# An audio tower with routed experts: the slot table of a group from mask products and eight transfers in place of sixteen scatters

**Profile.** How to read it: one execution, slowest core, us unless ns; L and a number is a source line. 1 busy time by engine, 2 the same in 40 slices (tenths; PEclk the granted TensorE clock), 3 DMA queues, 4 the chain that set the end, 5 groups by cost and what they waited for, 6 DMA issues and landing times.

```text
span 1597.0 us, 31261 instructions
## 1 busy us (share of the span) xinstructions
PE 1469.8 (92%) x9498; PEld 1428.3 (89%) x9498; DVE 1114.7 (70%) x3155; ACT 952.3 (60%) x2067; POOL 1167.1 (73%) x945
## 2 busy tenths in 40 slices
PE   5899999899992079999999999999999999999996
PEld 4898888799982079999999999999999999999996
DVE  3699999888986057666666676766666766766664
ACT  1577777667773046666566566665665666656653
POOL 1127777677776558878887888888888888887885
PEclk8999999999996589999999999999999999999998
DMA  1356666445433034544445445444454454444443
GB/s 40 96 140 124 124 148 126 87 78 92 88 81 75 1 88 94 104 103 93 104 96 102 103 94 104 103 92 105 97 101 103 93 103 104 95 102 100 97 104 48
DMA packets 171943, 152.94 MB, mean 96 GB/s; under 512 B 56722, under 2 KB 148753, under 8 KB 171778
## 3 DMA queue, kind: packets, MB, share of 16 engines
q0 software_dynamic: 61184, 63.62, 25.1%
q1 hardware_dynamic: 110594, 87.34, 21.1%
HBM read 56.90 MB, written 57.79 MB: 72 GB/s over the span
## 4 chain that ended last, share of the span: by engine, by line
PE 64%; issue 0%; DMA 0%; POOL 0%; SPq 0%; DVE 0%; ACT 0%; POOLq 0%
PE ps_hid L1264 30%; PE ps_y L1275 20%; PE ps_y L1277 9%; PE ps_xT L1249 4%; POOL out L1163 0%; DMA xrow<-normalized_tokens,tab 0%; DMA tab<-slot_table 0%; SPq L1132 0%; SPq L1129 0%; DVE xmain_lo L1207 0%; SPq L1137 0%; ACT xmain_hi L1172 0%; DVE xrest_lo L1208 0%; SPq L1127 0%; DVE yrow L1236 0%
## 5 line engine op out<-in xcount | busy, mean ns | idle before, releaser
L1163 POOL DMA_INDIRECT out<-yrow,tab x276 | 435.3, 1577 | 124.5 <-issue 100.9
L1275 PE MATMUL ps_y<-wout,hid_hi 128*128 128x384 f32 x1656 | 483.4, 362 | 0.0
L1151 POOL DMA_INDIRECT xrow<-normalized_tokens,tab x276 | 387.0, 1402 | 95.7 <-issue 67.4
L1228 DVE SCALAR_TENSOR_TENSOR hid_lo<-ps_hid,hid_hi 128x384 fp32r<-128x384 f32 x552 | 307.9, 558 | 197.4 <-ACT hid_hi L1193 197.4
L1277 PE MATMUL ps_y<-wout,hid_lo 128*128 128x192 f32 x1656 | 414.6, 250 | 0.0
L1193 ACT ACTIVATE hid_hi<-ps_hid 128x384 fp32r<-128x384 f32 x552 | 271.4, 492 | 221.7 <-PE ps_hid L1264 221.6
L1277 PEld LDWEIGHTS ps_y<-wout,hid_lo 128*128 128x128 f32 x1656 | 316.4, 191 | 0.0
L967 POOL DMA_INDIRECT slot_table<-entry,idx x256 | 255.9, 1000 | 81.3 <-issue 76.6
L1275 PEld LDWEIGHTS ps_y<-wout,hid_hi 128*128 128x128 f32 x1656 | 311.1, 188 | 0.0
L1201 ACT ACTIVATE yrow<-ps_y,tab 128x192 f32<-128x192 f32 x276 | 116.2, 421 | 160.3 <-PE ps_y L1277 159.0
L1264 PE MATMUL ps_hid<-xmain_hi,wmain_hi 128*128 128x384 f32 x552 | 187.6, 340 | 2.1 <-DVE xrest_lo L1208 2.1
(11 more groups left out here) (253 smaller groups left out, 2883.1 us busy)
## 6 DMA issues: line engine op xcount, KB each, us to landing
wrest<-wi_rest_all SPq DMA_DIRECT2D x92, 384.0 KB, 3.1
out<-h SPq DMA_DIRECT2D x64, 192.0 KB, 4.7
normalized_tokens<-xn SPq DMA_DIRECT2D x64, 192.0 KB
p<-in_x SPq DMA_DIRECT2D x127, 64.0 KB
wo_all<-in_L_ffn_wo SPq DMA_DIRECT2D x8, 576.0 KB
xrow<-normalized_tokens,tab POOLq DMA_INDIRECT x276, 3.3
out<-yrow,tab POOLq DMA_INDIRECT x276, 3.6
normalized_tokens<-xn SPq DMA_DIRECT2D x64, 64.0 KB
```

The lines of the kernel that those rows point to most:

```text
L1151: pool.indirect_dma_start(xrow[:, b % 3, j, :], None, xs_dram, bass.IndirectOffsetOnAxis(ap=tab[:, b % 4, j, 0:1].bitcast(I32), axis=0), b ...
L1163: pool.indirect_dma_start(out, bass.IndirectOffsetOnAxis(ap=tab[:, b % 4, j, 0:1].bitcast(I32), axis=0), yrow[:, b % 2, j, :], None, bound ...
L1228: dve.scalar_tensor_tensor(hid[1][:, f, :], ps_h[:, f % 3, 0:TB], 0.0, hid[0][:, f, :].bitcast(F32), ALU.max, ALU.subtract).then_inc(h_lo, 1)
L1275: pe.matmul(ps_y[:, j, 0:2 * D], slots_f[0], wout[:, b % 2, f, :, :].rearrange("p h d -> p (h d)"), start=(f == 0), stop=False)
```

**Timings so far.**

| | us |
|---|---|
| median of 3 runs | 1599.35 |
| the profiled execution, timed | 1598.69 |
| its span in the profile | 1597.0 |
| TensorE busy in the span | 1469.8 |
| VectorE busy | 1114.7 |
| ScalarE busy | 952.3 |
| GpSimd busy | 1167.1 |
| the 256 table scatters on GpSimd, busy | 255.9 |

**Reference program.**

```python
patches = _unfold_patches(x)
h = jnp.einsum('bpk,ek->bpe', jnp.einsum('bpd,kd->bpk', patches, W1), W2) + b2
h = h + attn(layernorm(h))            # softmax over 255 tokens + 8 memory rows
xg = layernorm(h).reshape(G, S, D)    # G = 16, S = 1020, C = 318
probs = jax.nn.softmax(jnp.einsum('gsd,de->gse', xg, w_router), axis=-1)
gate, idx = jax.lax.top_k(probs, 2)
mask = jax.nn.one_hot(jnp.swapaxes(idx, 1, 2).reshape(G, 2 * S), E, dtype=jnp.int32)
prio = jnp.cumsum(mask, axis=1) * mask - 1      # place of a choice in its expert's list
dispatch = jax.nn.one_hot(prio_se, C)           # places from C on are dropped
expert_in = jnp.einsum('gsec,gsd->egcd', dispatch, xg)
expert_out = relu(expert_in @ wi) @ wo
h = h + jnp.einsum('gsec,egcd->gsd', dispatch * gate_se[..., None], expert_out)
```

**Patch.**

`dispatch` and `entries` go. A group and expert has 320 slots, held as 16 runs of 20; 8 experts with 16 runs make 128 rows. VectorE makes for each of the 16 columns of choices a mask over the 128 rows (`is_run`) and one over the 20 places in a run (`is_low`). GpSimd multiplies `is_low` with five bf16 values (lane, tile number, and the gate in three parts). TensorE sums 16 products of 128 x 128 with 128 x 100, which gives the whole table of the group in PSUM. VectorE turns it into entries (slots that nobody took point to spare rows behind the tokens), and SP writes it, one transfer of 320 rows for each expert, at a row that it loads into a register. A later group's write covers the unused end of an earlier one's. The other edits (constants, waits, spare rows, a start fill of the eight rows of spare numbers) serve this.

```diff
+RUN = 20
+RUNS = 16
+NV = 5
+SPAN = RUN * RUNS
+TABLE_AT = 2 * DZ
+SPARE = 2 * TB
...
+                sp.wait_ge(routing.consts, NCONSTS)
+                for e in range(E):
+                    sp.dma_start(routing.junk[RUNS * e:RUNS * e + RUNS, :], routing.junk_once[:]).then_inc(filled, 16)
...
+            g = routed(t, 14)
+            if g is not None:
+                if g == 0:
+                    sp.wait_ge(filled, 16 * (5 + E))
+                routing.write(sp, g)
...
-            sending = [(g, t - (SPG * g + 12)) for g in range(G) if 0 <= t - (SPG * g + 12) < 4]
-            for g, quarter in sending:
-                if g == 0 and quarter == 0:
-                    pool.wait_ge(filled, 48)
-                routing.dispatch(pool, g, range(4 * quarter, 4 * quarter + 2))
...
-            for g, quarter in sending:
-                routing.dispatch(pool, g, range(4 * quarter + 2, 4 * quarter + 4))
-        for i in range(2):
-            pool.wait_ge(routing.sent[i], G // 2 * 256)
+            g = routed(t, 11)
+            if g is not None:
+                routing.contents(pool, g)
...
-                routing.entries(dve, g)
+                routing.homes(dve, g)
+            g = routed(t, 13)
+            if g is not None:
+                dve.wait_ge(filled, 16 * (5 + E))
+                routing.decode(dve, g, ps_h[:, TABLE_AT:TABLE_AT + NV * RUN])
...
+            g = routed(t, 13)
+            if g is not None:
+                pe.wait_ge(h_ready, min(t + 1, B))
+                routing.collect(pe, g, ps_h[:, TABLE_AT:TABLE_AT + NV * RUN])
...
-    def dispatch(self, pool, g, entries):
-
-        pool.wait_ge(self.idx_ready, g + 1)
-        for i in entries:
-            pool.indirect_dma_start(self.tab_dram, bass.IndirectOffsetOnAxis(ap=self.idx[:, g % 2, i:i + 1], axis=0),
-                                    self.entry[:, g % 2, i // TPG, i % TPG, :], None,
-                                    bounds_check=E * ECAP - 1, oob_is_err=False).then_inc(self.sent[g % 2], 16)
+    def homes(self, dve, g):
+
+        h = g
+
+        def step(i, ins, go_on=False):
+            ins.then_inc(self.home_steps, 1)
+            if not go_on:
+                dve.wait_ge(self.home_steps, 11 * h + i)
+
+        dve.wait_ge(self.exp_done, g + 1)
+        wait(dve, self.filed_ready, h)
+        wait(dve, self.collected, h)
+        wait(dve, self.written, 16 * E * (h - 1))
+        step(1, dve.tensor_reduce(self.tokens[:], self.expo[:, :, 0:E], AX.X, ALU.add), True)
+        step(2, dve.tensor_tensor(self.over[:], self.spread(self.sel[:], RUNS - 1),
+                                  self.steps20[:].unsqueeze(1).to_broadcast([128, 16, RUNS - 1]), ALU.is_ge))
+        step(3, dve.reciprocal(self.gates[:, 0:TPG], self.tokens[:]), True)
+        step(4, dve.tensor_reduce(self.run[:], self.over[:], AX.X, ALU.add), True)
+        step(5, dve.scalar_tensor_tensor(self.home[:], self.chosen[:].rearrange("p k t -> p (k t)"), float(RUNS),
+                                         self.away[:].rearrange("p k t -> p (k t)"), ALU.mult, ALU.add))
+        step(6, dve.tensor_tensor(self.gates[:, TPG:16], self.expo[:, :, E], self.gates[:, 0:TPG], ALU.mult), True)
+        step(7, dve.tensor_tensor(self.home[:], self.home[:], self.run[:], ALU.add), True)
+        step(8, dve.tensor_tensor(self.base_i[:, g % 2, :], self.base[0:1, :], self.taken[0:1, :], ALU.subtract), True)
+        step(9, dve.scalar_tensor_tensor(self.low[:], self.run[:], -float(RUN), self.sel[:], ALU.mult, ALU.add))
+        dve.sem_inc(self.homes_ready, 1)
+        step(10, dve.scalar_tensor_tensor(self.slot[:], self.sel[:], float(C), self.home[:], ALU.is_lt, ALU.mult), True)
+        step(11, dve.tensor_tensor(self.is_low[:], self.lows[:].unsqueeze(1).to_broadcast([128, 16, RUN]),
+                                   self.spread(self.low[:], RUN), ALU.is_equal))
+        dve.tensor_tensor(self.is_run[:], self.counter[:].unsqueeze(1).to_broadcast([128, 16, 128]),
+                          self.spread(self.slot[:], 128), ALU.is_equal).then_inc(self.masks_made, 1)
+        dve.sem_inc(self.route, STEPS - 22)
+
+    def contents(self, pool, g):
+
+        h = g
+
+        def step(i, ins):
+            ins.then_inc(self.part_steps, 1)
+            pool.wait_ge(self.part_steps, 5 * h + i)
+
+        pool.wait_ge(self.homes_ready, h + 1)
+        wait(pool, self.collected, h)
+        tiles = self.tile_no[:, g * TPG:(g + 1) * TPG].unsqueeze(1).to_broadcast([128, 2, TPG])
+        pool.tensor_copy(self.vals[:, :, 1].rearrange("p (k t) -> p k t", k=2), tiles).then_inc(self.part_steps, 1)
+        step(2, pool.tensor_copy(self.vals[:, :, 2], self.gates[:]))
+        step(3, pool.tensor_tensor(self.gleft[:], self.gates[:], self.vals[:, :, 2], ALU.subtract))
+        step(4, pool.tensor_copy(self.vals[:, :, 3], self.gleft[:]))
+        step(5, pool.tensor_tensor(self.vals[:, :, 4], self.gleft[:], self.vals[:, :, 3], ALU.subtract))
+        pool.wait_ge(self.home_steps, 11 * (h + 1))
+        pool.tensor_tensor(self.filed[:], self.is_low[:].unsqueeze(2).to_broadcast([128, 16, NV, RUN]),
+                           self.spread(self.vals[:], RUN), ALU.mult).then_inc(self.filed_ready, 1)
+
+    def collect(self, pe, g, bank):
+
+        h = g
+        pe.wait_ge(self.masks_made, h + 1)
+        pe.wait_ge(self.filed_ready, h + 1)
+        wait(pe, self.table_ready, h)
+        for i in range(16):
+            ins = pe.matmul(bank, self.is_run[:, i, :], self.filed[:, i, :, :].rearrange("p v l -> p (v l)"),
+                            start=(i == 0), stop=(i == 15))
+        ins.then_inc(self.collected, 1)
+
+    def decode(self, dve, g, bank):
+
+        h = g
+
+        def step(i, ins, go_on=False):
+            ins.then_inc(self.decode_steps, 1)
+            if not go_on:
+                dve.wait_ge(self.decode_steps, 3 * h + i)
+
+        dve.wait_ge(self.collected, h + 1)
+        lane, tile, shares = bank[:, 0:RUN], bank[:, RUN:2 * RUN], bank[:, 2 * RUN:NV * RUN]
+        step(1, dve.tensor_copy(self.whom[:], lane), True)
+        step(2, dve.scalar_tensor_tensor(self.empty[:], tile, 0.0, self.junk[:], ALU.is_equal, ALU.mult))
+        dve.tensor_reduce(self.table[:, g % 2, :, 1], shares.rearrange("p (v l) -> p l v", v=3), AX.X, ALU.add)
+        step(3, dve.scalar_tensor_tensor(self.whom[:], tile, 128.0, self.whom[:], ALU.mult, ALU.add))
+        dve.scalar_tensor_tensor(self.table[:, g % 2, :, 0].bitcast(I32), self.whom[:], float(B * 256), self.empty[:], ALU.add,
+                                 ALU.add).then_inc(self.table_ready, 1)
+
+    def write(self, sp, g):
+
+        h = g
+        sp.wait_ge(self.table_ready, h + 1)
+        wait(sp, self.written, 16 * E * h)
+        for e in range(E):
+            row = sp.value_load(self.base_i[0:1, g % 2, e:e + 1], min_val=0, max_val=(E - 1) * ECAP + G * C)
+            sp.dma_start(self.tab_dram[bass.ds(row, SPAN), :].rearrange("(h l) w -> h (l w)", l=RUN),
+                         self.table[RUNS * e:RUNS * e + RUNS, g % 2, :, :].rearrange("p l w -> p (l w)")).then_inc(self.written, 16)
 
...
-    def entries(self, dve, g):
-
-        ring = g % 2
-        if g >= 2:
-            dve.wait_ge(self.sent[ring], g // 2 * 256)
-        dve.wait_ge(self.exp_done, g + 1)
-        self.step(dve, g, 23, dve.tensor_reduce(self.tokens[:], self.expo[:, :, 0:E], AX.X, ALU.add), True)
-        self.step(dve, g, 24, dve.tensor_scalar(self.ok[:], self.sel[:], float(C), None, ALU.is_lt))
-        self.step(dve, g, 25, dve.reciprocal(self.tokens[:], self.tokens[:]), True)
-        self.step(dve, g, 26, dve.tensor_tensor(self.sel[:], self.sel[:], self.bsel[:], ALU.add), True)
-        self.step(dve, g, 27, dve.scalar_tensor_tensor(self.miss[:], self.ok[:], -FAR, self.far[:].rearrange("p k t -> p (k t)"),
-                                                       ALU.mult, ALU.add))
-        dve.tensor_copy(self.entry[:, ring, 0, :, 1], self.tokens[:])
-        dve.tensor_tensor(self.entry[:, ring, 1, :, 1], self.expo[:, :, E], self.tokens[:], ALU.mult)
-        dve.tensor_copy(self.entry[:, ring, :, :, 0].bitcast(I32),
-                        self.ids[:, g * TPG:(g + 1) * TPG].unsqueeze(1).to_broadcast([128, 2, TPG]))
-        dve.tensor_tensor(self.idx[:, ring, :], self.sel[:], self.miss[:], ALU.add).then_inc(self.route, 1)
-        dve.wait_ge(self.route, (g + 1) * STEPS)
-        dve.sem_inc(self.idx_ready, 1)
 
```

More of the change, by code:

```diff
@@ L46 @@
 POS_READ = 20
-NCONSTS = 17
+NCONSTS = 21
+RUN = 20
[4 more added lines that the diff above has]
+SPARE = 2 * TB
 NWEIGHTS = 6
@@ L53, in audio_tower @@
 def audio_tower(nc, x, W1, W2, b2, memory, Wq, bq, Wk, bk, Wv, bv, Wo, bo, Wr, wi, wo, out):
-    xs_dram = nc.dram_tensor("normalized_tokens", (B * 256 + TB, DW), F32, kind="Internal").ap()
+    xs_dram = nc.dram_tensor("normalized_tokens", (B * 256 + SPARE, DW), F32, kind="Internal").ap()
```

(98 more changed lines are left out.)

**Outcome.** The kernel now needs 4.3% more time.

The kernel after takes 1668.15 us (median; 1667.23 to 1669.71), against 1598.9 us before on the same chip: ratio 1.0432, interval [1.0414, 1.0451], 69 us slower. The forecast was 1613 us, 1590 to 1640.

A forecast was written before the change was run, and what follows sets the result against it. The prediction took VectorE and TensorE together to limit the token stage. From 1599.4 us it added 38 for the token loop and took off 24 for the stage's end, with the expert stage unchanged: 1613 us, range 1590 to 1640.

The forecast's parts named there:

- The end of the stage: After the token loop: homes 4.6, products 3, decode 1, eight transfers about 8 us replace two groups of scatters; gains 24 us.
- VectorE's new instructions: Token loop: 4.2 us more per group, about 1.4 of idle time usable, leaving 2.8 over 13 or 14 groups: +38 us.
- GpSimd's work: Token stage: with the scatters gone GpSimd answers sooner, but its answers are rarely waited for; no cost to VectorE given.
- TensorE's products and the SP queue: Token stage: sixteen products cost TensorE at most 2.5 us per group, mostly under VectorE's delay; no loop cost given for SP.

**Why the prediction was wrong.**

The prediction said 1613 us (1590 to 1640): the token loop 38 us longer, because VectorE gets 4.2 us more instructions per group and can hide 1.4 of them, and the stage's end 24 us shorter, because the last two groups need no scatters. Measured were 1668.15 us, 69 more than before. The direction was right, the size was not.

**The end of the stage: the number right, in part by luck.** From the last sequence's score maximum to the first table load are 50.4 us after and 74.1 before, 23.7 less against 24 forecast. The last group's eight transfers took 7.85 us of the issuing engine's time; the 8 of the prediction were an estimate for which it gave no row. The other parts were off and cancelled. The last group's steps began 28.5 us after the last maximum where they had begun 23.0 after it, which the prediction left out; GpSimd's multiplication and the products took 5.5 us in place of 3; and from the end of the transfers' issue to the first table load passed 2.2 us in place of 9.3.

**VectorE's new instructions: sized right, hidden less.** The new steps took 4.64 us for the masks with all that leads to them (4.6 forecast) and 0.82 for the decoding (0.8 forecast), against 1.16 before: 4.3 us more per group (4.2 forecast), or 4.5 with an idle time of 0.2 ahead of the decoding. Of these, 3.5 to 3.8 reached the kernel: with GpSimd's multiplication cut into pieces the loop took 484.6 us against 435.1 before, 49.5 us over 14 groups, in an execution that was 4 us faster than the median of that kernel. So 0.7 to 1.0 us were hidden, not 1.4. Masks of 4.5 us per group added to the kernel before, and nothing else, made it 58 us slower (1664.51 against 1606.49 us on the same chip): in this loop most of the time that VectorE gets more is kernel time.

**GpSimd's work was taken to be free: the step that failed.** The prediction spoke of GpSimd only as an engine for whose answers little waits, and put no price on what its new multiplication does to VectorE. In the kernel after, a VectorE product of 128x4 numbers that the change does not touch starts 0.09 us after GpSimd's 128x1600 multiplication and ends with it: 2.84 us where it takes 0.15, once per group. TensorE then waits 5.2 us for VectorE. With the same multiplication in 16 instructions the product took 0.32 us, the loop became 41.4 us shorter and the kernel took 1631.86 us, 37 less, though GpSimd worked longer (5.08 us against 2.91). With two fifths of the multiplication left (without the gate's three parts), the kernel took 1648.89 us. With the multiplication on VectorE itself, at 1.82 us, it took 1635.86.

**The main cause**, then, is VectorE's time in a loop that VectorE bounds. The loop lost 90.9 us. Some 50 to 54 remain once GpSimd's multiplication is cut into pieces, most of them from VectorE's own new instructions; 37 to 41 come from the hold by GpSimd's one long instruction. The end gives 23.7 back. Even with the multiplication in pieces the kernel stays 2% slower than the one before, so without the long hold, too, the new VectorE work outweighs what the end gives back. The prediction had 38 for the first and nothing for the second.

The Trainium skill, "SBUF — State Buffer", section "SBUF: two separate sides", says that VectorE and GpSimd share a port pair as an exclusive lock, and that whichever starts first blocks the other for its whole instruction: a GpSimd operation, or a VectorE operation in a two-port mode or, where the GpSimd operation reads SBUF, with two SBUF inputs. The trace agrees in both directions: VectorE's 128x4 product with two such inputs held for 2.84 us, GpSimd's 128x16 subtraction lasting 2.23 us beside the mask; and the 16 pieces, with 0.32 us, agree with "for the whole instruction". The Trainium skill, "GPSIMD Engine Reference", section "Engine selection", puts elementwise work with two inputs on GpSimd at about twice VectorE's time; here it was 2.91 against 1.82 us, 1.6 times.

**TensorE's products and the SP queue: right to leave out.** The sixteen products took 0.90 us per group, under the bound of 2.5, and between 100 and 520 us of the kernel after no engine waited for a transfer.

**What stays open.** By the two profiled executions, breaking up the hold is worth 3.0 us per group (41.4 over 14); by the times of the kernels it is 2.6 (37 over 14), where the product was shortened by 2.5. Whether TensorE's clock after the longer pause, shown below, adds anything is not shown. The pieces still lengthen four VectorE operations by about 0.8 us per group together, so a part of the 50 to 54 us may still be hold; and how much of the loss in the kernel before with two masks added comes from GpSimd's stretched power function is open.

**What to carry to other kernels.**

Where VectorE bounds a loop, price every long GpSimd operation on SBUF as if it could stand in VectorE's queue: look which VectorE operation with two SBUF inputs runs beside it, and if it cannot be moved, cut it into short instructions, even if GpSimd then needs longer in sum, as long as nothing waits for its end. Work that leaves an engine with slack (here 256 scatters on GpSimd) for the engine that bounds the loop was worth here only what its absence saved at the stage's end, 23.7 us. A mask that is compared against every row costs by its elements: 0.48 us for 320 of them and 2.29 for 2048, which was about half of the 4.3 us that VectorE got more per group.

**What the runs showed of the hardware.**

An indirect transfer's instruction on GpSimd can be stretched as well: it took 2.96 us beside VectorE's masks in the kernel before with two masks added, where the median of that kernel's 256 is 0.98.

A VectorE operation with a single source was held too: with the large mask made twice, a conversion of 128x8 numbers took 2.60 us beside GpSimd's multiplication, where its median is 0.17.

TensorE's granted clock fell to its lower level (1.2 GHz of 2.4) after the pause of 5.2 us that VectorE's masks and the hold made together; in the stretch from 334 us it is at the upper one again. Stretches of the kernel after:

```profile
core 0: us, PE busy (x) PEld busy (x) DVE busy (x) ACT busy (x) POOL busy (x), PEclk, DMA share, GB/s
320.00:325.00 5.00, 4.83 (x31) 4.21 (x29) 4.72 (x19) 3.76 (x10) 3.27 (x4) 1.00 0.02 3
...
330.00:333.00 3.00, 2.64 (x12) 2.67 (x12) 2.86 (x12) 1.84 (x5) 0.37 (x1) 0.50 0.10 26
334.00:338.00 4.00, 4.00 (x27) 3.78 (x27) 3.00 (x17) 3.10 (x8) 0.00 (x0) 1.00 0.40 117
```

With the multiplication in pieces TensorE's pause at the same place was 2.7 us, and the clock stayed at the upper level:

```profile
308.50:311.50 3.00, 2.87 (x19) 2.59 (x20) 2.86 (x10) 1.84 (x5) 3.00 (x10) 1.00 0.73 201
```

VectorE was busy for 2.86 of the 3.00 us at the lower clock, so it hardly waited for the slower TensorE there; that the clock costs this kernel anything is not shown.
